# A third key position for GpSimd in rounds with a gate, row numbers copied by ScalarE, and a gate with fifteen operations

## The edit

It has three parts. The number of key positions that GpSimd multiplies becomes three for the chunks 4, 6, 8, 10, 12 and 14, whose products fall in the rounds with a gate of eight tiles, and VectorE multiplies ten of these. The copies of the row numbers into the token rows go from GpSimd (`send`) to ScalarE (`token_rows`). The gate no longer multiplies its exponentials by the reciprocal sum: the first expert is the one whose shifted logit is zero, its weight is the reciprocal itself, and the second weight is one product at the end. Before the step `softmax_lower` a gate now has four picking operations (one of them earlier, in place of the product that left) and behind it seven, where there were six and six. In the last attention round the picks stand ahead of the residual statistics.

```diff
-JP = 2
+JP = {n: 2 + (n % 2 == 0 and n > 2) for n in range(NC)}
@@ GpSimd, send
                 earlier_sent(pool, g)
-                for j in range(TOP):
-                    G.tensor_copy(xrow[j][buf][:, :, C:C + 1].bitcast(I32).rearrange("p t a -> p (t a)"),
-                                  result_row[:, j, g * TPC:(g + 1) * TPC]).then_inc(s_meta, 1)
-                pool.wait_ge(s_meta, TOP * g + TOP)
@@ GpSimd, last_products
-                    ins = G.tensor_tensor(view(qk[par], C, CT * (KS - JP) + L * b, [CT, JP], [1, L]),
-                                          view(q_copy, C, L * b, [0, JP], [1, L]),
-                                          view(k[par], C, LP * b + KS - JP, [1, JP], [1, L]), ALU.mult)
+                    ins = G.tensor_tensor(view(qk[par], C, CT * (KS - JP[c]) + L * b, [CT, JP[c]], [1, L]),
+                                          view(q_copy, C, L * b, [0, JP[c]], [1, L]),
+                                          view(k[par], C, LP * b + KS - JP[c], [1, JP[c]], [1, L]), ALU.mult)
@@ TensorE, ranks
-                    pe.wait_ge(s_g, GS * i + GS)
+                    pe.wait_ge(s_g, GS * i + GS - 1)
@@ ScalarE, token_rows
-                    ins.then_inc(s_rows if j else s_xrow, 1)
+                    if j == 0:
+                        ins.then_inc(s_xrow, 1)
+                for j in range(TOP):
+                    ins = nc.scalar.copy(xrow[j][g % 4][:, :, C:C + 1].bitcast(I32).rearrange("p t a -> p (t a)"),
+                                         result_row[:, j, g * TPC:(g + 1) * TPC])
+                ins.then_inc(s_rows, 1)
@@ VectorE, products
-                V.tensor_tensor(view(qk[par], C, L * b, [CT, KS - JP], [1, L]),
-                                view(banks, C, 512 + L * b, [0, KS - JP], [1, L]),
-                                view(k[par], C, LP * b, [1, KS - JP], [1, L]), ALU.mult).then_inc(s_qk, 1)
+                V.tensor_tensor(view(qk[par], C, L * b, [CT, KS - JP[c]], [1, L]),
+                                view(banks, C, 512 + L * b, [0, KS - JP[c]], [1, L]),
+                                view(k[par], C, LP * b, [1, KS - JP[c]], [1, L]), ALU.mult).then_inc(s_qk, 1)
@@ VectorE, the gate: gate_reciprocal, gate_probabilities and gate_pick become
+            def gate_reciprocal(group):
                 n, t0 = tiles_of(group), TPC * GATED[group][0]
+                gate_step(group, 4)
+                V.reciprocal(weight[:, 0, t0:t0 + n], gs[:, 0:n]).then_inc(s_g, 1)
+
+            def first_pick(group, i):
+
+                n = tiles_of(group)
+                h = hot[:, 0, 0:n, :]
+                gate_step(group, 5 + i)
+                if i == 0:
+                    ins = V.scalar_tensor_tensor(h, lg[:, 0:n, :], 0.0, ranks_of(n), ALU.is_equal, ALU.mult)
+                elif i == 1:
+                    ins = V.tensor_reduce(gm[:, 0:n], h, AX.X, ALU.max)
+                elif i == 2:
+                    ins = V.tensor_tensor(h, ranks_of(n), per_tile(gm, n), ALU.is_equal)
                 else:
+                    ins = V.scalar_tensor_tensor(lg[:, 0:n, :], h, -2.0, pr[:, 0:n, :], ALU.mult, ALU.add)
+                ins.then_inc(s_g, 1)
+
+            def second_pick(group, i):
+
+                n, t0 = tiles_of(group), TPC * GATED[group][0]
+                h = hot[:, 1, 0:n, :]
+                gate_step(group, 9 + i)
+                if i == 0:
+                    ins = V.tensor_reduce(gs[:, 0:n], lg[:, 0:n, :], AX.X, ALU.max)
+                elif i == 1:
+                    ins = V.tensor_tensor(h, lg[:, 0:n, :], per_tile(gs, n), ALU.is_equal)
                 elif i == 2:
+                    ins = V.tensor_tensor(h, h, ranks_of(n), ALU.mult)
                 elif i == 3:
+                    ins = V.tensor_reduce(gm[:, 0:n], h, AX.X, ALU.max)
                 elif i == 4:
+                    ins = V.tensor_tensor(h, ranks_of(n), per_tile(gm, n), ALU.is_equal)
                 elif i == 5:
+                    ins = V.tensor_tensor(chosen[:, 0:n, :], hot[:, 0, 0:n, :], h, ALU.add)
                 else:
+                    ins = V.tensor_tensor(weight[:, 1, t0:t0 + n], gs[:, 0:n], weight[:, 0, t0:t0 + n], ALU.mult)
+                ins.then_inc(s_g, 1)
@@ VectorE, attention(c)
                     gate_reciprocal(gated)
-                    gate_probabilities(gated)
+                    first_pick(gated, 0)
...
+                if gated is not None and c == NC - 1:
+                    for i in range(1, 4):
+                        first_pick(gated, i)
+                    for i in range(7):
+                        second_pick(gated, i)
                 if inside(0):
                     residual_stats(c)
                     residual_moments(c)
                 if c == NC - 1:
                     residual_shift(c)
-                if gated is not None:
-                    gate_pick_all(gated, 0)
+                if gated is not None and c != NC - 1:
+                    for i in range(1, 4):
+                        first_pick(gated, i)
                 if inside(1):
                     softmax_lower(c + 1)
-                if gated is not None:
-                    gate_pick_all(gated, 1)
+                if gated is not None and c != NC - 1:
+                    for i in range(7):
+                        second_pick(gated, i)
```

More of the change, by code:

```diff
@@ L322, in tower @@
         s_rank = sem("s_rank")
-        s_pr = sem("s_pr")
-        s_hot = sem("s_hot")
         s_slot = sem("s_slot")
-        s_meta = sem("s_meta")
         s_scat = [sem(f"s_scat{i}") for i in range(4)]
@@ L1546, in gate_sum @@
                 V.tensor_reduce(gs[:, 0:n], pr[:, 0:n, :], AX.X, ALU.add).then_inc(s_g, 1)
[L1548 to L1557, removed]
@@ L1559, in gate_pick, with gate_step @@
-            def gate_pick(group, j, i):
-                n, t0 = tiles_of(group), TPC * GATED[group][0]
[L1563 to L1571, removed]
-                else:
-                    dve.wait_ge(s_g, done + i)
-                if i == 1:
-                    ins = V.tensor_reduce(weight[:, j, t0:t0 + n], values, AX.X, ALU.max)
+            def gate_step(group, i):
+                dve.wait_ge(s_g, GS * group + i - 1)
@@ new lines, in ranks_of @@
+            def ranks_of(n):
+                return view(expert_rank, TT, 0, [0, n], [1, NE])
+            def gate_reciprocal(group):
+                n, t0 = tiles_of(group), TPC * GATED[group][0]
+                gate_step(group, 4)
[10 more added lines that the diff above has]
+                    ins = V.tensor_tensor(h, ranks_of(n), per_tile(gm, n), ALU.is_equal)
+                else:
+                    ins = V.scalar_tensor_tensor(lg[:, 0:n, :], h, -2.0, pr[:, 0:n, :], ALU.mult, ALU.add)
+                ins.then_inc(s_g, 1)
@@ L1576, in gate_pick @@
+            def second_pick(group, i):
[6 more added lines that the diff above has]
+                    ins = V.tensor_tensor(h, lg[:, 0:n, :], per_tile(gs, n), ALU.is_equal)
                 elif i == 2:
-                    ins = V.tensor_tensor(h, values, view(weight, TT, NT * j + t0, [1, n], [0, NE]), ALU.is_equal)
+                    ins = V.tensor_tensor(h, h, ranks_of(n), ALU.mult)
@@ L1578, in gate_pick @@
                 elif i == 3:
-                    ins = V.tensor_tensor(h, h, rank, ALU.mult)
+                    ins = V.tensor_reduce(gm[:, 0:n], h, AX.X, ALU.max)
                 elif i == 4:
-                    ins = V.tensor_reduce(best, h, AX.X, ALU.max)
+                    ins = V.tensor_tensor(h, ranks_of(n), per_tile(gm, n), ALU.is_equal)
                 elif i == 5:
-                    ins = V.tensor_tensor(h, rank, per_tile(gs, n), ALU.is_equal)
-                elif j == 0:
-                    ins = V.scalar_tensor_tensor(lg[:, 0:n, :], h, -2.0, pr[:, 0:n, :], ALU.mult, ALU.add)
-                else:
-                    ins = V.tensor_tensor(chosen[:, 0:n, :], hot[:, 0, 0:n, :], h, ALU.add)
```

## The program it belongs to

```python
h = _L0_tok_ref(x, ...)                      # windows of 5 frames @ W, relu, batch norm over all tokens
h = h + _L0_attn_ref(_layernorm(h), ...)
h = h + _L0_ffn_ref(_layernorm(h), ...)

# _L0_attn_ref: H = 16 heads, K = 13 keys around each position
attn = jnp.einsum('bhld,bhlkd->bhlk', q, k_win) + rpb[:, rpb_idx][None]
attn = jax.nn.softmax(attn, axis=-1)
out = jnp.einsum('bhlk,bhlkd->bhld', attn, v_win)

# _L0_ffn_ref: NUM_EXPERTS = 8, TOP_K = 2
logits = xf @ Wg + bg
probs = jax.nn.softmax(logits, axis=-1)
_, top_idx = jax.lax.top_k(probs, TOP_K)
mask = jnp.any(top_idx[:, :, None] == jnp.arange(NUM_EXPERTS)[None, None, :], axis=1)
comb = probs * mask
for e in range(NUM_EXPERTS):
    out = out + comb[:, e:e + 1] * (gelu(xf @ W1[e] + b1[e]) @ W2[e] + b2[e])
```

## Baseline

| what | value |
|---|---|
| median of 3 runs | 753.99 us (753.52 to 754.82) |
| the profiled execution | 756.47 us, span 754.7 us |
| busy: TensorE, VectorE, GpSimd, ScalarE | 635.7, 632.9, 534.6, 421.6 us |
| chain that ended last | PE 44%, VectorE 39%, issue 6%, ScalarE 5%, DMA 3%, GpSimd 1% |
| costliest lines of that chain | VectorE `qk` L1457 9%, PE L847 9%, VectorE `chan` L1496 6% |

### One profiled run, no edit

How to read it: one execution, slowest core, us unless ns; L and a number is a source line. 1 busy time by engine, 2 the same in 40 slices (tenths; PEclk the granted TensorE clock), 3 DMA queues, 4 the chain that set the end, 5 groups by cost and what they waited for, 6 DMA issues and landing times.

```text
span 754.7 us, 16302 instructions
## 1 busy us (share of the span) xinstructions
PE 635.7 (84%) x5095; PEld 418.7 (55%) x5095; DVE 632.9 (84%) x1296; ACT 421.6 (56%) x968; POOL 534.6 (71%) x519
## 2 busy tenths in 40 slices
PE   6877369998998889988898878748899999999980
PEld 3445125455563555535565345545687887887770
DVE  4757758998999999999999998856788899999975
ACT  3459432564345634455344432235677899998881
POOL 5548815543897888978888777748677777777763
PEclk9995668999999999999999989767999999999996
DMA  7544300000001100011000114315333555566524
GB/s 190 157 112 140 125 1 1 0 1 1 12 19 29 30 26 11 22 28 30 22 12 26 30 30 185 120 43 151 110 106 92 147 155 146 154 174 168 157 81 124
DMA packets 76656, 59.78 MB, mean 79 GB/s; under 512 B 8654, under 2 KB 70711, under 8 KB 76064
## 3 DMA queue, kind: packets, MB, share of 16 engines
q1 hardware_dynamic: 65216, 40.34, 19.2%
q0 software_dynamic: 11360, 18.43, 8.0%
HBM read 31.80 MB, written 28.30 MB: 80 GB/s over the span
## 4 chain that ended last, share of the span: by engine, by line
PE 44%; DVE 39%; issue 6%; ACT 5%; DMA 3%; POOL 1%; DVEq 1%; SPq 1%; POOLq 0%; ACTq 0%
DVE qk L1457 9%; PE banks L847 9%; DVE chan L1496 6%; PE banks L836 4%; PE banks L1031 3%; PE banks L1033 3%; PE banks L1032 3%; PE banks L1049 3%; PE banks L1047 3%; PE banks L1045 3%; DVE chan L1783 3%; PE banks L807 2%; DVE banks L1473 2%; DVE mx L1471 2%; DVE p_lo L1487 2%
## 5 line engine op out<-in xcount | busy, mean ns | idle before, releaser
L418 POOL TENSOR_TENSOR chan<-chan 128x504 f32<-128x504 f32 (+1 forms) x87 | 139.1, 1620 | 65.7 <-DVE chan L1496 63.3
L1496 DVE TENSOR_TENSOR chan<-banks,v 128x819 f32<-128x819 f32 x128 | 125.0, 1005 | 18.8 <-PE banks L847 15.7
L675 POOL DMA_INDIRECT slots<-xrow,idx x96 | 96.0, 1000 | 37.3 <-issue 33.6
L1308 ACT ACTIVATE chan<-banks,cols 128x384 f32<-128x384 f32 x196 | 104.1, 582 | 13.5 <-PE banks L1033 9.3
L1783 DVE SCALAR_TENSOR_TENSOR chan<-chan 128x384 f16<-128x384 f32 x196 | 104.4, 553 | 3.2 <-ACT chan L1315 0.9
L1457 DVE TENSOR_TENSOR qk<-banks,k 128x2772 f32<-128x2772 f32 x32 | 97.0, 3034 | 8.1 <-ACT q_copy L1211 8.1
L1045 PE MATMUL banks<-qk,chan 128*128 x588 | 101.3, 219 | 0.8 <-DVE chan L1783 0.8
L1049 PE MATMUL banks<-qk,chan 128*128 x588 | 101.2, 219 | 0.0
L1047 PE MATMUL banks<-qk,chan 128*128 x588 | 101.2, 219 | 0.0
L729 POOL DMA_INDIRECT results<-bias,ids x72 | 78.7, 1093 | 24.4 <-issue 20.6
L847 PE MATMUL banks<-p_hi,head_expand 128*128 128x504 f16 (+1 forms) x256 | 68.1, 360 | 27.9 <-ACT p_hi L1156 20.9
(11 more groups left out here) (243 smaller groups left out, 1499.1 us busy)
## 6 DMA issues: line engine op xcount, KB each, us to landing
pool_mem<-slots SPq DMA_DIRECT2D x49, 198.0 KB
qk<-results SPq DMA_DIRECT2D x32, 252.0 KB
pool_mem<-in_L_ffn_W_dram SPq DMA_DIRECT2D x16, 256.0 KB, 3.2
w_halves<-pool_mem SPq DMA_DIRECT2D x32, 128.0 KB, 2.1
out_dram<-tokens SPq DMA_DIRECT2D x16, 252.0 KB
qk<-in_x_dram SPq DMA_DIRECT2D x15, 256.0 KB, 3.8
qk<-w_halves SPq DMA_DIRECT2D x1, 3072.0 KB, 12.2
slots<-pad POOLq DMA_DIRECT2D x8, 198.0 KB, 3.4
```

Of the source, the lines that this page charges most:

```text
L418: return eng.tensor_tensor(into, into, more, ALU.add)
L675: pool.indirect_dma_start(out=slots, out_offset=bass.IndirectOffsetOnAxis(ap=idx[i % 4][:, j, at + t:at + t + 1], axis=0), in_=xrow[j][buf ...
L1308: nc.scalar.activation(act32[u % 2][:, BLK * i:BLK * i + BLK], bank[i][:, 0:BLK], ACT.Gelu_apprx_tanh, bias=b1_c[:, bass.ds(e * FC + i, 1) ...
L1496: V.tensor_tensor(view(pv, C, SUB * g, [CT, KS], [1, SUB]), by_key(4 + 2 * (g % 2)), view(v[par], C, LP * b + SUB * t, [1, KS], [1, SUB]), ...
```

## Timing with the edit

Run time went down by 1.0%.

The changed kernel takes 749.12 us (median of 8 runs, 745.10 to 751.09). Over the same period the kernel before took 757.36 us (median of 8, 753.52 to 758.86), so the ratio, estimated from all runs, is 0.990 with a 95% interval of 0.9877 to 0.9923: faster by 1.0%, or 7.6 us. (The two medians differ by 8.2 us.) The profiled execution of the changed kernel took 745.1 us with a span of 743.3 us. The traces, one execution of each kernel, are compared stretch by stretch.

The account below looks back on a forecast made before the run. VectorE and TensorE were taken to set attention's pace in turns, GpSimd close behind. Gains of 6.3 us in six rounds, about 0.5 us in each of rounds 13 and 14 and 1.5 us summed to 8.8 us; less a little: 745.5 us, range 741.5 to 750.

Parts of the forecast that it names:

- six rounds lose 0.27 us of a product, the other product being hidden: Attention, six rounds: VectorE loses one key position in two products; only the second counts, 0.27 us a round.
- GpSimd's 2.11 us of waiting covers its longer products: Round with a gate: GpSimd's extra key position, 1.26 us, less the copies it loses, fits into its 2.11 us of waiting.
- the rival of the prediction: GpSimd, over a microsecond late in gate rounds, delays additions, projection and residual: 757 us; slower by over 0.2% given 0.04.
- three operations less ahead of the lower half, 0.78 us a round: Six attention rounds: three gate operations fewer on VectorE before the lower half, at 0.26 us each, 0.78 us a round.
- The pick that was added behind the lower half: VectorE, behind the lower half: the seventh pick costs nothing, hidden in the 1.10 us wait for the spreading matmuls.
- 0.5 us in each of rounds 13 and 14: Attention rounds 13 and 14: the gates of single chunks give about 0.5 us in each.
- 1.5 us for the picks that move in the last round: Last attention round: picks moved ahead of the residual fill a wait for the projection, about 1.5 us, an estimate.
- I take off a little for ScalarE's copies: ScalarE: two more small copies ahead of its queries take a little, given no figure, off the 8.8 us sum.

## Afterwards

### Why the prediction was right in its sum and wrong in some of its steps

The prediction was 745.5 us with a range of 741.5 to 750; 749.12 us was measured, within it. The forecast ratio was 0.989 (745.5 over 753.99) and the measured one 0.990. The agreement is luck in part: two large terms, one of each sign, were missing from the sum.

**The main cause.** The gate with three operations less ahead of the lower half of the softmax, and with its last picks moved, made the kernel faster, and the third key position on GpSimd took about half of that back, because GpSimd's longer product held up one small VectorE operation. With the new gate alone (two key positions on GpSimd in every round, the row numbers copied by GpSimd) the kernel took 0.9808 of the time before (0.9759 to 0.9857). With the third key position alone, in the kernel before, it took 1.0093 (1.0067 to 1.0119). Together, with the copies on ScalarE, it is 0.990 (0.9877 to 0.9923).

**Step "six rounds lose 0.27 us of a product, the other product being hidden": right in itself, but not free.** VectorE's product went from 3035 to 2772 ns, and the wait ahead of the softmax maximum grew by 0.26 us, so that only one of the two counted. What the step left out follows.

**Step "GpSimd's 2.11 us of waiting covers its longer products": this is the one that failed.** I asked only whether GpSimd would be late for its next work, and it was not: it still waits 1.40 us, so the rival of the prediction, late additions and 757 us, did not come. (A third position costs GpSimd 0.44 us in each product, where I took 0.63 us.) But while GpSimd multiplied, VectorE was held up. The gate's subtraction, of the largest logit from the eight of each token, reads two operands from SBUF, and where a GpSimd product that reads SBUF was running, it took until 0.08 us after the end of that product: 1.02 us instead of 0.26 us in round 6, 4.5 us over six rounds. With the gate's maximum in PSUM, so that the subtraction reads only one operand from SBUF, it took 0.22 us beside the same product of GpSimd, and the kernel took 743.92 us, 0.9835 of before (0.981 to 0.9859). The Trainium skill, in "SBUF — State Buffer", section "Who interferes with whom", says that a VectorE instruction with two SBUF inputs contends with a GpSimd instruction that reads SBUF, and one with a single SBUF input does not. The trace agrees, with these 1.02 and 0.22 us. In the kernel before the subtraction ended 0.08 us after GpSimd's product in round 6 and was hardly longer for it, so it stood at the edge: with the third key position alone, which makes the product end later, it took 1.39 us there and 6.1 us more over the six rounds.

**Step "three operations less ahead of the lower half, 0.78 us a round": right.** With the new gate alone the way from the maximum to the lower half of round 6 was 9.95 us, against 10.76 us before: 0.81 us less. With the whole change the maximum came at 263.33 and the lower half at 273.75, 0.34 us less than before. That is 0.27 + 0.78 - 0.76 us for the product, the picks and the held-up subtraction, 0.29 us. The pick that was added behind the lower half was hidden, as forecast.

**What was missing: TensorE's clock.** In a round with an eight-tile gate TensorE waits for the upper half of the probabilities and then for the lower half, before the matmuls that spread them. In all six such rounds of the kernel before, the second wait was 1.74 to 1.75 us, and behind it the granted clock fell to the lower of its two levels for part of the time (0.79 over 8 us). With the change, and with the new gate alone, that wait is 0.94 us. With the change the granted clock then stayed at 1.00 in rounds 2, 4 and 12, with the new gate alone in four of the six, and with the change less its third key position in five. With the third key position alone the wait was again 1.74 to 1.75 us and the clock fell in all six. But the length of the waits does not say which rounds keep the clock: with the change rounds 10 and 12 had the same two waits, of 1.65 and 0.94 us, and a granted clock of 0.79 and 1.00. What decides there stays open. A round that keeps the clock is shorter: from the lower half of round 2 to the next maximum it was 14.63 us instead of 15.44 us. The difference could be seen ahead of the prediction: in the chain of the kernel before, the same two projection matmuls took 0.84 us in round 5 and 1.68 us in round 6, and I gave it no term. The Trainium skill, in "TensorE: Matmul & The Clock Gate", section "HAM oscillation — how this bites in real kernels", tells of matmuls that start at the lower clock after a wait. The trace agrees in part: in round 6 of the kernel before the matmuls behind the second wait began at 278.83 us with the granted clock at 1.00, it was 0.50 from 279.10 to 282.50 us, and then 1.00 again. No run here changed the wait alone, so the share of the clock is read from the traces, not isolated: 0.6 to 0.8 us for a round that keeps it.

Put together, the six rounds from the maximum of round 2 to that of round 13 gained 4.9 us (265.24 to 260.36 us), where 6.3 us were forecast. From the maxima to the lower halves they gained 2.1 us: the forecast 6.3 us less the 4.5 us of the subtraction, and 0.3 us that I can't place. From the lower halves to the next maxima, where the clock counts, they gained 2.5 us, and 0.3 us lies in round 9.

**Step "0.5 us in each of rounds 13 and 14": wrong, they gave nothing.** From the maximum of round 13 to that of round 14 the changed kernel takes 25.61 us (430.34 to 455.95), against 25.28 us before, and from there to the residual statistics of the last round 33.29 us against 32.95 us: 0.7 us more in all, not 1.0 us less. In round 13 the lower half comes 0.77 us sooner, but the clock behind it is 0.57 against 0.67, and a multiplication of the slots with two SBUF operands takes 1.06 us against 0.58 us while GpSimd adds. With the new gate alone round 13 took 24.74 us, so it did gain 0.5 us there.

**Step "1.5 us for the picks that move in the last round": right.** With them back behind the residual statistics, the way from there to the first expert matmul was 17.33 us against 15.90 us: 1.4 us. The kernel's ratio of 0.992 (0.9898 to 0.9943) was not clear of 0.990.

**Step "I take off a little for ScalarE's copies": no cost was seen.** With two key positions the kernel took 0.9804 of before with ScalarE's copies and 0.9808 without them. With three, moving them back to GpSimd lengthened the hold-up to 1.39 us and more from round 4 on, 1.9 us in all in the trace. The ratio was then 0.9927 (0.9896 to 0.9957), not clear of 0.990, so that this is worth anything in the time is not shown.

From the maximum of round 2 to the first expert matmul the changed kernel gained 6.3 us (341.45 to 335.16 us), where the steps above had forecast 8.8 us. The rest of the measured gain lies outside this stretch and isn't explained here. The maximum of round 2 came 1.3 us sooner in the profiled execution, but it moves between 169.76 and 171.87 us over the kernels. And the experts' part was 3.8 us shorter (238.16 us against 242.0 us), while the other variants had 240.5 to 243.1 us with the same program of that part. So the sum agreed with the measured time more closely than its terms did.

### What to carry to other kernels

Before you give GpSimd more work on SBUF, look for what VectorE runs beside it. In these traces a small `tensor_tensor` with two SBUF operands that starts while a `tensor_tensor` runs on GpSimd ends only after that one, by 0.02 to 0.16 us, in each of the 141 cases between the maximum of round 2 and the experts in the eight traces: the gate's subtraction of 64 elements took up to 1.63 us instead of 0.22 us, and an addition of 8 elements takes 0.35 us beside GpSimd's additions and 0.15 us elsewhere. The sign in a trace is an operation of 64 elements that takes 1 us and ends just after GpSimd's does. It doesn't show as a wait. One operand in PSUM removed it here. And where two engines take turns, compare the granted clock behind TensorE's waits in rounds with and without them, and count that a shorter wait may also keep the clock, without being sure of it in any one round.

### What I had not expected of the hardware

Moving 0.26 us of a large product from VectorE to GpSimd, which had 2.11 us of spare time, made the kernel before slower by 0.9% (763.27 us, ratio 1.0093). An operation that needs 0.22 us took up to 1.63 us. And two rounds of one kernel in which TensorE waited equally long, 1.65 and 0.94 us, went on at a granted clock of 0.79 and of 1.00 over the 8 us that follow.
